# Four-layer graph kernel: second-layer weights partly made in the first layer, and products that read V in place

### What is the reference?

```python
x = ln(x + L0(x, adj))      # relu(adj @ (f1 * (adj @ (x @ W1)))), then adj @ (f2 * (adj @ (h1 @ W2)))
x = ln(x + L1(x, adj))      # two-head masked attention over the neighbours
x = ln(x + L2(x, adj))      # distance layer, below
x = ln(x + L3(x, adj))      # adj @ (x @ weight) + bias, relu, then max over the neighbours

def L2(z, dist_matrix):
    h = z @ W + B
    mask = (dist_matrix < 0.5) & ~eye
    r = where(mask, dist_matrix, 1.0)
    S = where(mask, exp(-(1.0 / r - 1.0 / mu[0]) ** 2 / (2.0 * sigma[0] ** 2)), 0.0)
    return S @ h
```

### Which lines change?

The products take their blocks straight from V (or Vb), and VS with its DMA copies and semaphores is gone. Where TensorE waited until all eight evictions into V, or all four banks, were done, it now waits for those that the next step or small matmul needs. In eight of the first 24 units a second tile becomes a distance weight (`w_kept`, `w_corrected`, `w_step`), in buffers that lie in X, whose load moves to the end of the third product; it is stored to a fifth part of `s_d`. Each step of the distance layer then makes three weights and loads a fifth one into U. Its distance loads are issued ahead of those of the made tiles, and the two halves of xT are loaded ahead of the first A.

```diff
-        VS = sb("VS", [P, NBUF, 2, P])
+        Mt = sb("Mt", [P, 2, QC], BF16)
...
+        wr = X[:, 0:NT // 2, :].rearrange("p t c -> p (t c)")
+        wu = X[:, NT // 2:NT, :].rearrange("p t c -> p (t c)")
+        def made_too(n):
+            return 4 + n % ITERS % 3
+        def live(n):
+            return [k for k in range(4, 8) if k != made_too(n)]
+        also = [u for u in range(6 * ITERS) if made_too(u) == 4 + u // (2 * ITERS)]
+        def live_count(n, b=3):
+            return 3 * n + sum(k // 2 <= b for k in live(n))
...
-            def load_V(b, j, v):
-                sp.dma_start(VS[:, b, :, :], v[:, ds(j, 2), :]).then_inc(vs_in[b], 16)
...
+            def first_loads(p):
+                for u in range(2 * ITERS * p, 2 * ITERS * (p + 1)):
                     for b in range(NBUF):
-                        sp.wait_ge(a_out[b], u0)
+                        sp.wait_ge(a_out[b], u)
                         if b % 2 == 0:
-                            sp.wait_ge(mk[b // 2], u0)
+                            sp.wait_ge(mk[b // 2], u)
                         if b == 0:
-                            sp.wait_ge(s_cut, u0)
-                        load_A(b, blk(0, 0, b ^ swap), 0)
-                        load_V(b, blk(0, 0, b ^ swap), v)
-                else:
-                    for b in range(NBUF):
-                        sp.wait_ge(a_out[b], u0)
-                        load_A(b, blk(0, 0, b ^ swap), 0)
-                    sp.wait_ge(v_ready, ready)
-                    for b in range(NBUF):
-                        load_V(b, blk(0, 0, b ^ swap), v)
-                sp.wait_ge(v_ready, ready)
+                            sp.wait_ge(s_cut, u)
+                        if b == 2 and any(i < u for i in also):
+                            sp.wait_ge(w_cut, sum(i < u for i in also))
+                        load_A(b, blk(u // ITERS % 2, u % ITERS, b ^ swapped(p)), u // ITERS % 2)
...
+            load_x(0, 8, x_in)
+            load_x(8, NT, xb_in)
             for p in range(4):
-                product_loads(USES_L0 + 2 * ITERS * p, v_of(p), swapped(p), 2 * p + 2, True)
-                if p == 0:
+                first_loads(p)
+                if p == 2:
+                    sp.wait_ge(w_out, 16 * len(also))
                     sp.dma_start(X[:, :, :], x.rearrange("(t p) c -> p t c", p=P)).then_inc(x_in, 16)
...
             def load_live(b, n):
 
-                j = (16 * (n // ITERS) + 8 * n + 2 * b) % NT
-                load_A(b, j, n // ITERS)
+                ks = [k for k in live(n) if k // 2 == b]
+                h, first, m = n // ITERS, (16 * (n // ITERS) + 8 * n) % NT, len(ks)
+                at = ks[0] % 2 * HALF
+                sp.dma_start(A[b][:, at:at + m * HALF].rearrange("p (k n) -> p k n", k=m),
+                             adjT[(first + ks[0]) * P:(first + ks[0] + m) * P, h * HALF:(h + 1) * HALF]
+                             .rearrange("(k p) n -> p k n", p=P)).then_inc(a_in[b], 16)
+            def load_more(n):
+                r = (4 * 2 * ITERS + n) * P
+                sp.dma_start(U[:, 4 * (n % 2) + made_too(n) - 4, :], s_d[r:r + P, :]).then_inc(u_in[n % 2], 16)
...
             for w in range(2):
                 sp.wait_ge(s_out[w], 8 * USES_L2)
+            sp.wait_ge(w_out, 16 * len(also))
             for b in range(2):
                 load_made(b, 0)
             sp.wait_ge(att_out, 64)
             load_live(3, 0)
             sp.wait_ge(x_ready, 2)
+            for n in range(2):
+                load_more(n)
             sp.dma_start(BB, L2B.partition_broadcast(P)).then_inc(l2c_in, 16)
-            sp.wait_ge(v_ready, 10)
-            for b in range(NBUF):
-                load_V(b, 2 * b, V[:, :, :])
             for n in range(1, 2 * ITERS):
-                j = (16 * (n // ITERS) + 8 * n) % NT
+                for b in range(2, 4):
+                    sp.wait_ge(t_made, live_count(n - 1, b))
+                    load_live(b, n)
+                if n > 1:
+                    for b in range(2, 4):
+                        sp.wait_ge(a_out[b], n - 1 + USES_L2)
+                    load_more(n)
                 for b in range(2):
                     sp.wait_ge(a_out[b], n + USES_L2)
                     load_made(b, n)
-                    load_V(b, j + 2 * b, V[:, :, :])
-                for b in range(2, 4):
-                    sp.wait_ge(t_made, 4 * (n - 1) + 2 * (b - 1))
-                    load_live(b, n)
-                for b in range(2, 4):
-                    sp.wait_ge(a_out[b], n + USES_L2)
-                    load_V(b, j + 2 * b, V[:, :, :])
 
 
             for b in range(NBUF):
                 sp.wait_ge(a_out[b], USES_L3)
             sp.dma_start(cand2.rearrange("p t n -> p (t n)"), cand_d).then_inc(cand_in, 16)
-            product_loads(USES_L3, V[:, :, :], 0, 11, False)
+            last_loads(USES_L3)
...
+                    v, base = v_of(p), 8 + 8 * p + 4 * h
                     if it == 0:
                         pe.wait_ge(acc_free, 8 * p + 4 * h)
+                    if p == 0 and h == 0:
+                        pe.wait_ge(ms_free, 2 * it + 2)
+                    elif h == 0 and it % 2 == 0:
+                        pe.wait_ge(v_ready, 2 * p + 1 + it // 2)
                     for b in range(NBUF):
                         pe.wait_ge(a_in[b], 16 * (u + 1))
-                        pe.wait_ge(vs_in[b], 16 * (u + 1))
                         for m in range(8):
                             jj, k = m // 4, m % 4
-                            ins = pe.matmul(bank(k), VS[:, b, jj, :],
+                            ins = pe.matmul(bank(k), v[:, blk(h, it, b ^ swapped(p)) + jj, :],
                                             A[b][:, jj * HALF + k * BANK:jj * HALF + (k + 1) * BANK],
                                             start=it == 0 and b == 0 and jj == 0,
                                             stop=it == ITERS - 1 and b == NBUF - 1 and jj == 1)
                             if m == 7:
                                 ins.then_inc(a_out[b], 1)
                             at = 8 * b + m
-                            if it == 0 and at == 0:
-                                pe.wait_ge(ms_free, 8 + 8 * p + 4 * h)
                             if at in RANK_AT:
+                                if it == 0 and RANK_AT[at] < 2:
+                                    pe.wait_ge(ms_free, base - 3 + RANK_AT[at])
                                 rank(u, RANK_AT[at])
                             if at in TURN_AT:
+                                if it == 0 and TURN_AT[at] < 2:
+                                    pe.wait_ge(ms_free, base - 1 + TURN_AT[at])
...
             pe.wait_ge(acc_free, 32)
-            drain()
+            l2_from = ms.n - 8
             for n in range(2 * ITERS):
                 h = n // ITERS
-                for b in range(NBUF):
-                    if b < 2:
+                if n < 4:
+                    pe.wait_ge(ms_free, l2_from + 2 * n + 2)
+                order = [0, 1, 2, 3, made_too(n)] + live(n)
+                for i, j in enumerate(order):
+                    b, jj = j // 2, j % 2
+                    if i in (0, 2):
                         pe.wait_ge(a_in[b], 16 * (USES_L2 + A_L1[b] + n + 1))
-                    pe.wait_ge(vs_in[b], 16 * (USES_L2 + n + 1))
-                    for m in range(8):
-                        jj, k = m // 4, m % 4
+                    if i == 4:
+                        pe.wait_ge(u_in[n % 2], 16 * (n // 2 + 1))
+                    if i > 4:
+                        pe.wait_ge(e_made, 3 * n + i - 4)
+                    for k in range(4):
                         at = slice(jj * HALF + k * BANK, jj * HALF + (k + 1) * BANK)
-                        live = 2 * (b - 2) + jj
-                        if b >= 2 and k == 0:
-                            pe.wait_ge(e_made, 4 * n + live + 1)
-                        rhs = A[b][:, at] if b < 2 else U[:, 4 * (n % 2) + live, k * BANK:(k + 1) * BANK]
-                        ins = pe.matmul(bank(4 * h + k), VS[:, b, jj, :], rhs,
-                                        start=n % ITERS == 0 and b == 0 and jj == 0,
-                                        stop=n % ITERS == ITERS - 1 and b == NBUF - 1 and jj == 1)
-                    ins.then_inc(a_out[b], 1)
+                        rhs = A[b][:, at] if b < 2 else U[:, 4 * (n % 2) + j - 4, k * BANK:(k + 1) * BANK]
+                        ins = pe.matmul(bank(4 * h + k), V[:, (16 * h + 8 * n) % NT + j, :], rhs,
+                                        start=n % ITERS == 0 and i == 0,
+                                        stop=n % ITERS == ITERS - 1 and i == 7)
+                    if all(m // 2 != b for m in order[i + 1:]):
+                        ins.then_inc(a_out[b], 1)
...
+            l3_from = ms.n - 8
             for u in range(2 * ITERS):
                 h = u // ITERS
+                if u < 4:
+                    pe.wait_ge(ms_free, l3_from + 2 * u + 2)
...
```

(148 more changed lines are left out.)

### What does the profiler show before the change?

One profiled execution on the slowest core, in us unless ns is written; L12 is line 12 of the kernel. 1 busy time (PEld: TensorE's weight loads), 2 busy tenths in 40 slices (PEclk: granted clock), 3 DMA queues, 4 the chain that ended last, 5 costly groups with the idle time before them and its releaser, 6 DMA issues.

```text
span 2661.6 us, 24559 instructions
## 1 busy us (share of the span) xinstructions
PE 2400.3 (90%) x7824; PEld 1136.6 (43%) x7889; DVE 1974.3 (74%) x3474; ACT 969.9 (36%) x1053; POOL 303.5 (11%) x397
## 2 busy tenths in 40 slices
PE   8999999999999999499999995668877999889993
PEld 4444444444444444344444444423334444333441
DVE  4666666767676776589999988677767662899987
ACT  4554545454545455320000006789982010000000
POOL 2000000000000000000000000000000004675240
PEclk9999999999999999699999996889888999999997
DMA  9989998989898999134344331366536888554521
GB/s 348 355 319 345 351 347 330 351 327 350 316 350 315 348 332 350 72 122 160 129 158 156 130 131 58 119 234 231 232 140 265 328 325 325 125 147 137 143 66 32
DMA packets 143442, 625.45 MB, mean 235 GB/s; under 512 B 13856, under 2 KB 43328, under 8 KB 89696
## 3 DMA queue, kind: packets, MB, share of 16 engines
q1 hardware_dynamic: 118960, 538.54, 55.1%
q0 software_dynamic: 19040, 51.31, 6.2%
q10 hardware_dynamic: 5328, 34.15, 3.1%
HBM read 522.95 MB, written 75.83 MB: 225 GB/s over the span
## 4 chain that ended last, share of the span: by engine, by line
PE 69%; DVE 13%; ACT 9%; issue 6%; DMA 2%; POOL 1%; SPq 0%; ACTq 0%; DVEq 0%; POOLq 0%
PE PS L735 32%; PE PS L848 17%; PE PS L937 8%; PE PS L915 5%; DVE OT L1808 4%; PE PS L720 2%; DVE R L1685 2%; DVE R L1692 2%; DVE st L1416 2%; ACT R L1219 2%; PE PS L710 1%; POOL V L653 1%; ACT R L1241 1%; ACT X L1108 1%; PE PS L695 1%
## 5 line engine op out<-in xcount | busy, mean ns | idle before, releaser
L735 PE MATMUL PS<-A,VS 128*128 128x512 f32 x2048 | 982.2, 601 | 15.1 <-ACT R L1029 10.5
L735 PEld LDWEIGHTS PS<-A,VS 128*128 128x128 f32 x2048 | 370.2, 191 | 351.9 <-issue 327.8
L848 PE MATMUL PS<-R 128*128 128x512 f32 x1024 | 441.1, 592 | 0.0
L915 PE MATMUL PS<-A,R 128*128 128x512 fp8e4 x1536 | 338.9, 381 | 22.4 <-DVE OT L1808 20.8
L1577 DVE SCALAR_TENSOR_TENSOR R<-R,VS 128x1024 f32<-128x1024 f32 x256 | 322.7, 1280 | 17.8 <-PE PS L848 17.0
L978 ACT ACTIVATE R<-PS,cols 128x512 bf16<-128x512 f32 x256 | 173.6, 678 | 433.8 <-PE PS L710 367.9
L1351 DVE TENSOR_SCALAR R<-R 128x512 bf16<-128x512 bf16 x256 | 74.5, 291 | 343.6 <-ACT R L978 343.6
L1808 DVE TENSOR_TENSOR OT<-OT,PS 128x2048 f32<-128x2048 f32 x126 | 288.0, 2285 | 31.9 <-PE PS L915 29.6
L848 PEld LDWEIGHTS PS<-R 128*128 128x128 f32 x1024 | 193.9, 190 | 240.6 <-issue 237.3
L915 PEld LDWEIGHTS PS<-A,R 128*128 128x128 bf16 x1536 | 145.1, 98 | 216.0 <-DVE OT L1808 49.4
L1369 DVE MAX8 R<-PS 128x8 bf16<-128x128 f32 x1024 | 223.2, 281 | 0.0
(11 more groups left out here) (238 smaller groups left out, 2440.3 us busy)
## 6 DMA issues: line engine op xcount, KB each, us to landing
A<-in_adjT SPq DMA_DIRECT2D x208, 2048.0 KB, 9.2
onehot_d<-R POOLq DMA_DIRECT2D x128, 256.0 KB, 7.2
A<-s_d SPq DMA_DIRECT2D x16, 2048.0 KB, 7.6
A<-onehot_d SPq DMA_DIRECT2D x32, 1024.0 KB, 7.0
s_d<-R ACTq DMA_DIRECT2D x16, 1024.0 KB, 9.3
s_d<-OT ACTq DMA_DIRECT2D x16, 1024.0 KB, 9.0
VS<-V SPq DMA_DIRECT2D x124, 128.0 KB, 7.8
VS<-R SPq DMA_DIRECT2D x64, 128.0 KB, 10.6
```

The source lines that it names most:

```text
L735: ins = pe.matmul(bank(k), VS[:, b, jj, :], A[b][:, jj * HALF + k * BANK:jj * HALF + (k + 1) * BANK], start=it == 0 and b == 0 and jj == 0 ...
L848: last = pe.matmul(agg_bank(q, k, e), Y[:, k, s, :], QA[:, n % 4, e * BANK:(e + 1) * BANK], start=s == 0, stop=s == NT - 1)
L915: last = pe.matmul(bank(4 * (g % 2) + i), OP[:, e, j, :], hot[:, k, j % HOTS, i * BANK:(i + 1) * BANK], start=e == 0, stop=e == 2)
```

### How fast was the old version?

| | |
|---|---|
| median of 3 runs | 2666.18 us (2664.49 to 2668.15) |
| the profiled execution | 2663.64 us, span 2661.6 us |
| TensorE matmul / VectorE / ScalarE busy | 2400.3 / 1974.3 / 969.9 us (90 / 74 / 36% of the span) |
| first layer, units 0 to 31 | 24 to 1072 us of the span |
| distance layer, its matmuls | 1702.2 to 1993.2 us |
| last layer's product, its matmuls | 2032.3 to 2257.6 us |
| in the chain, the long Ln pieces of the distance layer start at | 1772.03, 1810.09, 1846.22, 1884.30, 1920.44, 1956.58 us |
| a run of 64 matmul records (as many as a step of eight tiles has) without interruption | 27.47 us |
| TensorE waited for the copy of rows at the start of the distance layer / of the last product | 3.0 / 2.8 us |

### What was predicted before the run?

The prediction took ScalarE's order of passes to set the distance layer's step. It summed 54 us gained there, 15 from reading V in place and 12 lost to added passes: 57 us less, 2609 us, range 2586 to 2634.

### Faster or slower?

The kernel now needs 2.5% less time.

| | before | after |
|---|---|---|
| median of four runs | 2666.76 us | 2597.88 us (2597.01 to 2602.01) |
| ratio | | 0.9746, 95% interval 0.9729 to 0.9762 |
| span of the profiled execution | 2661.6 us | 2595.4 us |
| TensorE matmul / VectorE / ScalarE busy | 2400.3 / 1974.3 / 969.9 us | 2395.7 / 1972.0 / 989.0 us |
| DMA packets, MB moved | 143442, 625.45 | 117073, 608.65 |

The account below looks back on a forecast made before the run.

Parts of the forecast that it names:

- The main cause: Distance layer: TensorE waits 52.3 us for weights, ScalarE's order sets the step; three tiles instead of four save 51 us.
- the 4.6 us that the prediction took off: Distance step: one tile fewer loses one ScalarE pair, Square and Exp, with its gap behind a Newton step, 4.6 us.
- The other 2.0 us: Distance step: one tile fewer also loses one Ln on ScalarE, 2.0 us.
- the fourth guess: Distance step: the Exp of the fourth tile's guess hides behind VectorE, so nothing was taken off for it.
- The 36.7 us: Distance layer: the step time before the change, forecast to become about 30.1 us, still above TensorE's 27.5.
- the first two terms: 15 us for reading V in place with the start and boundaries; distance loads put ahead, 8 us less 5.
- Loads of distance tiles put ahead: Distance layer, second step: VectorE stood 12.22 us for tiles queued late; loads put ahead return some 8 us.
- The feared late landing of made tiles: Distance layer: made tiles now land behind the distance tiles, a loss of 5 us.
- Reading V in place with finer waits and the first loads reordered: Copy waits 3.0 and 2.8 us, draining about 2, start perhaps 4, product boundaries 3: 15 us gained.
- The added passes in the first layer: Eight units gain three VectorE and four ScalarE passes; these fit, but hold-ups and ends of halves cost 12 us.
- a hold-up of 1 us in each of the eight units: First layer: in-order queues now and then delay the small matmuls that wait for VectorE and ScalarE, 1 us a unit.
- The way to the slower side: First layer: added passes stall coupled chunks a full pass each, 80 us against 69 gained, 2677 us; slower had chance 0.04.

### Why was the prediction right, and where its terms were off?

- The main cause was forecast and holds. In the distance layer TensorE waited for weights (52.3 us), and the order of ScalarE's and VectorE's passes set a step. With one tile of four taken out, a step went from 36.1 us to 29.65 (30.1 was forecast), and the layer's product from 283.5 to 233.6 us with the same order of loads: 49.9 us (51 forecast). For the whole kernel, two variants that both leave out the added work in the first layer, and differ in whether a distance step makes four tiles or three and loads the other, took 2633.20 and 2584.21 us: 49.0 us, the largest part of the 69. One step of the chain of waits, before and after (start us, us, what):

```profile
1821.32 2.28 DVE R L1685
1823.60 2.21 DVE R L1692
...
1825.91 2.29 DVE R L1685
1828.20 2.21 DVE R L1692
...
1830.51 2.29 DVE R L1685
1832.80 2.21 DVE R L1692
```

```profile
1720.44 1.92 ACT R L1273
...
1724.59 2.28 DVE R L1766
1726.87 2.21 DVE R L1773
...
1729.18 2.29 DVE R L1766
1731.47 2.21 DVE R L1773
...
1733.70 2.10 ACT R L1292
1735.83 1.91 ACT R L1295
1737.74 1.99 ACT R L1292
...
1741.69 1.28 ACT L1270
1742.98 3.90 ACT R L1270 x2
```

  After: a guess (Exp, L1273), VectorE's product and Newton passes for two tiles (L1766, L1773), Square and Exp (L1292, L1295), a table load and the next Ln (L1270). Before, the chain held these two VectorE passes (L1685, L1692) three times. So the 4.6 us that the prediction took off as ScalarE's Square and Exp with the gap of 0.55 us before them are, in the chain, a pair of VectorE passes; the sizes agree because ScalarE's pairs follow VectorE's (ScalarE stands 0.56 us for a Newton pass before a Square). The other 2.0 us are an Ln, as forecast, and the fourth guess was hidden. The 36.7 us from which the prediction subtracted is a little high: most steps before took 36.14 us.
- The whole, by four runs in a row that differ by one part each: V in place, finer waits and the order of the first loads 26.0 us, distance tiles loaded ahead 8.3 (the single runs of these two overlap), one tile fewer a step 49.0, the added work in the first layer -13.7; together 69.7. The prediction had 15, 3, 51 and -12, together 57. So the total is 12 us too small because of the first two terms, and the change gained 69 us.
- Loads of distance tiles put ahead were given 8 us, less 5 for made tiles that land late. Putting the order back alone made the kernel 11 us slower, 2608.96 us. The wait of the second step, which the prediction counted, was only part: the trace of that run has twelve waits for distance tiles, 37.9 us in all, against 2.7. The feared late landing of made tiles cost 4.7 us of TensorE's time in four waits. The term was right in sign and too small: with three tiles a step the order was worth 11 us of the kernel and 15.5 of the layer's product, with four tiles 8 and 4.9.
- Reading V in place with finer waits and the first loads reordered was given 15 us in all, of which 3 us at the product boundaries. This term was mis-sized at the boundaries: these parts alone made 2641.54 us of 2667.56, 26 us, and the first layer became 17.6 us shorter. Nearly all of that lies at four of the seven ends of half products inside the layer, which became 2.9, 4.6, 4.4 and 4.6 us shorter; one more gave 1.0 us and two nothing. Before, TensorE stopped at each of the four for 2.6 us until all banks were evicted, and behind three of these stops the next matmuls ran at half the clock, two records in 2.0 to 2.1 us instead of 1.02. The wait table listed 10.5 us for the four, and the prediction entered 3. The wait for evictions has no line in the trace any more; no run separates the waits for one bank from the products that read V in place.
- The added passes in the first layer were given 12 us and cost 18.2 us there, by a run without them; 13.7 us of that reached the end. The picture of a hold-up of 1 us in each of the eight units failed: the tiles in units 0, 9 and 13 cost 0.15 us or nothing that can be told from their neighbours, some 1.4 us stand behind unit 18's, and those in units 3, 4, 7 and 22 cost about 16 us. Units 3 and 7 end a half product, where TensorE needs the last MAX8 results (2.42 us of wait each, and half the clock behind it). In unit 4 ScalarE waited for the store of unit 3's weight, and in unit 22 the loads waited for the store of its own, and TensorE then stopped for 1.73 and 2.21 us. In the first layer the two errors, 15 us too little gained at the boundaries and 6 too little lost, go against each other; gain and cost there happen to be nearly equal, which is why it shows +0.6 us.
- Not in the sum: the first step's cuts stand ahead of the ELU passes on VectorE, and three instead of four give 3.6 us (that stage takes 46.5 us in the kernels with three tiles and 50.2 with four and the same loads). The kernel behind the last product took 2.6 us longer, in every variant alike (409.5 to 410.0 us against 407.2): in the changed kernel 1.3 us of it lie in one stretch where 61 matmul records were busy for 14.87 instead of 13.25 us at a granted clock of 0.90 instead of 1.00, and the cause is open.
- The way to the slower side, a full pass of delay in every chunk that has one added, did not come about: in units 4 to 7 VectorE was busy for 88.11 of 131 us before, and it took the passes in, except where TensorE waits for all that is queued.

### What carries over to other kernels?

Where several engines pass tiles along a chain, count what one tile adds to the chain of a step and not its busy time. Work moved to a stage where VectorE and ScalarE have idle time was nearly free here, except at the places where the leading engine waits for their last result (ends of accumulation groups) or where a load or the next pass waits for its store. A stop of TensorE can cost more than its length, since the matmuls behind it may run at half speed for some microseconds: here four stops of 2.6 us were worth 16 us, and waits for one bank instead of four, with the operands read in place, took them away. When a step gets shorter, look again at the order in which the queue issues its loads: loads on the chain first, even at equal bytes.

### What did the runs show of the hardware?

- Less stopping in one stage did not all add up to the end: with 18.2 us less in the first layer, the attention layer's same 1283 matmul records were busy for 493.60 instead of 489.83 us. The difference lies in its small matmuls ahead of the large product, where the granted clock was 0.63 instead of 0.70; the reason is open.
- A change of ScalarE's function table cost 1.28 us and no more: after an Exp that starts at 1710.11 us and takes 1.92, the load starts at 1712.04 and the Ln at 1713.34. The Trainium skill, "ScalarE: Activation LUTs", section "What ACT_TABLE_LOAD costs", gives 1283 ns for the load, as here, and 1380 ns for a drain beside it; no such time stands in this trace, and the measurement decides.

```profile
1710.11 1.92 ACT R L1295
...
1712.04 1.28 ACT L1270
...
1713.34 5.79 ACT R L1270 x3
```
